# Fused row sums, batched small vector operations and narrower semaphore waits in an attention plus mixture-of-experts kernel

### Which function is being tuned?

```python
L_q = exterior(q1, q2)          # 6 products p1[i]*p2[j] - p1[j]*p2[i] for 16 heads,
L_k = exterior(k1, k2)          # divided by their norm
JL_k = L_k @ _J6.T
attn = softmax(where(causal, einsum('bqhc,bkhc->bhqk', L_q, JL_k) * 6**-0.5, -inf))
v = (x @ W_v + b_v).reshape(B, T, H, 64)
out = einsum('bhqk,bkhd->bqhd', attn, v).reshape(B, T, D) @ W_o + b_o
x = layernorm(x + out)
...
scores = softmax(x @ w_router)              # top 2 of 8 experts, renormalised: comb
h = silu(einsum('td,edh->eth', x, w_gate)) * einsum('td,edh->eth', x, w_up)   # 1408 wide
y = einsum('etd,te->td', einsum('eth,ehd->etd', h, w_down), comb)
x = layernorm(x + y)
```

### Which lines change?

Four things are changed. `ext_front` writes its twelve products to twelve slots, with one `drain` behind all of them and one behind the six subtractions, and sums the six squares by five additions instead of a `reduce_sum`. `vmm` and `qmm` wait for the count of `xt` that their own tile left, where they waited for the latest count emitted. In the layer norm of block B the two `reduce_sum` go; their sums are taken by `accum_out` of the residual addition and of the squaring. The same is done in the layer norm of block D, where the last expert's accumulation into `acc` also gives the row sum.

```diff
                 def tile_prep(idx, src_ap, row0, xT_list, xT_slot, xT_free):
...
                     P.emit("vector", lambda v: v.drain(), inc="xt")
+                    xt_count[idx] = P.val("xt")
...
                     for c, (i, j) in enumerate(PAIRS):
-                        P.emit("vector", lambda v, i=i, j=j: v.tensor_mul(
-                            prodA[:], kk_sb[:, o1 + i: o1 + 64: 4], kk_sb[:, o2 + j: o2 + 64: 4]))
-                        P.emit("vector", lambda v, i=i, j=j: v.tensor_mul(
-                            prodB[:], kk_sb[:, o1 + j: o1 + 64: 4], kk_sb[:, o2 + i: o2 + 64: 4]))
-                        P.emit("vector", lambda v: v.drain())
+                        P.emit("vector", lambda v, i=i, j=j, c=c: v.tensor_mul(
+                            prodAll[:, 2 * c, :], kk_sb[:, o1 + i: o1 + 64: 4], kk_sb[:, o2 + j: o2 + 64: 4]))
+                        P.emit("vector", lambda v, i=i, j=j, c=c: v.tensor_mul(
+                            prodAll[:, 2 * c + 1, :], kk_sb[:, o1 + j: o1 + 64: 4], kk_sb[:, o2 + i: o2 + 64: 4]))
+                    P.emit("vector", lambda v: v.drain())
+                    for c in range(C6):
                         P.emit("vector", lambda v, c=c, lb=lb: v.tensor_tensor(
-                            Lraw[lb][:, :, c], prodA[:], prodB[:], ALU.subtract))
-                        P.emit("vector", lambda v: v.drain())
+                            Lraw[lb][:, :, c], prodAll[:, 2 * c, :], prodAll[:, 2 * c + 1, :], ALU.subtract))
+                    P.emit("vector", lambda v: v.drain())
...
-                    P.emit("vector", lambda v: v.reduce_sum(ssb[:], Lsq[:], axis=AX.X))
+                    for k in range(3):
+                        P.emit("vector", lambda v, k=k: v.tensor_add(
+                            sst[:, k, :], Lsq[:, :, 2 * k], Lsq[:, :, 2 * k + 1]))
                     P.emit("vector", lambda v: v.drain())
-                    P.emit("vector", lambda v: v.tensor_scalar_max(ssb[:], ssb[:], 1e-24))
+                    P.emit("vector", lambda v: v.tensor_add(sst[:, 0, :], sst[:, 0, :], sst[:, 1, :]))
+                    P.emit("vector", lambda v: v.drain())
+                    P.emit("vector", lambda v: v.tensor_add(sst[:, 1, :], sst[:, 0, :], sst[:, 2, :]))
+                    P.emit("vector", lambda v: v.drain())
+                    P.emit("vector", lambda v: v.tensor_scalar_max(ssb[:], sst[:, 1, :], 1e-24))
...
                     P.emit("tensor", vmm,
-                           waits=[("xt", P.val("xt")), ("ss", kt - 1), ("wA", W_SETUP)], inc="mmv")
+                           waits=[("xt", xt_count[kt]), ("ss", kt - 1), ("wA", W_SETUP)], inc="mmv")
...
                     P.emit("tensor", qmm,
-                           waits=[("xt", P.val("xt")), ("ss", NKT + s_ - 1), ("wA", W_SETUP)], inc="mmv")
+                           waits=[("xt", xt_count[NKT + 2 * s_ + 1]), ("ss", NKT + s_ - 1), ("wA", W_SETUP)], inc="mmv")
...
-                        P.emit("vector", lambda v: v.tensor_tensor(y1b_t[:], y1a_t[:], xqr_t[:], ALU.add))
+                        P.emit("vector", lambda v: v.scalar_tensor_tensor(
+                            y1b_t[:], y1a_t[:], 1.0, xqr_t[:], ALU.mult, ALU.add, accum_out=stq[:, 0:1]))
                         P.emit("vector", lambda v: v.drain(), inc="y1a")
                         Y1A = P.val("y1a")
-                        P.emit("vector", lambda v: v.reduce_sum(stq[:, 0:1], y1b_t[:], axis=AX.X))
-                        P.emit("vector", lambda v: v.drain())
...
-                        P.emit("vector", lambda v: v.tensor_tensor(y1b_t[:], y1a_t[:], y1a_t[:], ALU.mult))
-                        P.emit("vector", lambda v: v.drain())
-                        P.emit("vector", lambda v: v.reduce_sum(stq[:, 1:2], y1b_t[:], axis=AX.X))
+                        P.emit("vector", lambda v: v.scalar_tensor_tensor(
+                            y1b_t[:], y1a_t[:], 1.0, y1a_t[:], ALU.mult, ALU.mult, accum_out=stq[:, 1:2]))
...
+                    if e == NE - 1:
+                        P.emit("vector", lambda v, e=e, t=t: v.scalar_tensor_tensor(
+                            acc_t[:, t, :], pD[:], comb_t[:, t, e:e + 1], acc_t[:, t, :],
+                            ALU.mult, ALU.add, accum_out=st2[:, 0:1]),
+                            waits=[("dmm", P.val("dmm"))])
...
-                        P.emit("vector", lambda v, t=t: v.reduce_sum(st2[:, 0:1], acc_t[:, t, :], axis=AX.X),
...
-                        P.emit("vector", lambda v: v.tensor_tensor(sq2[:], xc2[:], xc2[:], ALU.mult))
-                        P.emit("vector", lambda v: v.drain())
-                        P.emit("vector", lambda v: v.reduce_sum(st2[:, 1:2], sq2[:], axis=AX.X))
+                        P.emit("vector", lambda v: v.scalar_tensor_tensor(
+                            sq2[:], xc2[:], 1.0, xc2[:], ALU.mult, ALU.mult, accum_out=st2[:, 1:2]))
```

More of the change, by code:

```diff
@@ L149, in build_program @@
                 Lsq = sbA("Lsq", [128, H, C6], F32)
-                prodA = sbA("prodA", [128, H], F32)
-                prodB = sbA("prodB", [128, H], F32)
+                prodAll = sbA("prodAll", [128, 12, H], F32)
+                sst = sbA("sst", [128, 3, H], F32)
                 ssb = sbA("ssb", [128, H], F32)
@@ L197, in build_program @@
                 P.emit("vector", lambda v: v.drain())
+                xt_count = {}
                 def tile_prep(idx, src_ap, row0, xT_list, xT_slot, xT_free):
@@ L786, in build_program @@
                            inc="dmm")
[L787 to L790, removed]
+                    if e == NE - 1:
[3 more added lines that the diff above has]
+                            waits=[("dmm", P.val("dmm"))])
+                    else:
+                        P.emit("vector", lambda v, e=e, t=t: v.scalar_tensor_tensor(
+                            acc_t[:, t, :], pD[:], comb_t[:, t, e:e + 1], acc_t[:, t, :],
+                            ALU.mult, ALU.add),
+                            waits=[("dmm", P.val("dmm"))])
                     P.emit("vector", lambda v: v.drain(), inc="acc")
@@ L793, in build_program @@
                         ob = t % 2
-                        P.emit("vector", lambda v, t=t: v.reduce_sum(st2[:, 0:1], acc_t[:, t, :], axis=AX.X),
+                        P.emit("vector", lambda v: v.tensor_scalar(st2[:, 0:1], st2[:, 0:1], 1.0 / D, None, ALU.mult),
                                waits=[("acc", P.val("acc"))])
-                        P.emit("vector", lambda v: v.drain())
-                        P.emit("vector", lambda v: v.tensor_scalar(st2[:, 0:1], st2[:, 0:1], 1.0 / D, None, ALU.mult))
                         P.emit("vector", lambda v: v.drain())
```

### What did one profiled run look like?

One profiled execution on the slowest core, in us unless ns is written; L12 is line 12 of the kernel. 1 busy time (PEld: TensorE's weight loads), 2 busy tenths in 40 slices (PEclk: granted clock), 3 DMA queues, 4 the chain that ended last, 5 costly groups with the idle time before them and its releaser, 6 DMA issues. The chain is left out here.

```text
span 4674.3 us, 49665 instructions; the slowest of 8 cores (4662.1 to 4674.3 us)
## 1 busy us (share of the span) xinstructions
PE 3351.7 (72%) x14468; PEld 1306.4 (28%) x14468; DVE 1288.8 (28%) x3254; ACT 947.0 (20%) x1940; POOL 95.1 (2%) x42
## 2 busy tenths in 40 slices
PE   3433432264785788488884889989897989898896
PEld 1211222111111111111112334434343434343342
DVE  2444444324214211511114111121211212122127
ACT  0000000131451555166650101101010101011010
POOL 0000000000000000000000000000000000000000
PEclk8666655555555555555555899999999999999998
DMA  3000112200000000000003451331505151514101
GB/s 66 28 27 28 32 50 64 57 1 16 5 1 16 5 1 1 21 1 1 1 5 35 49 50 26 31 44 13 62 1 57 19 50 26 50 25 46 30 10 63
DMA packets 215022, 129.87 MB, mean 28 GB/s; under 512 B 188640, under 2 KB 188640, under 8 KB 214768
## 3 DMA queue, kind: packets, MB, share of 16 engines
q0 software_dynamic: 200944, 76.35, 14.3%
q1 hardware_dynamic: 13824, 50.34, 3.3%
HBM read 192.51 MB, written 8.39 MB: 43 GB/s over the span
## 5 line engine op out<-in xcount | busy, mean ns | idle before, releaser
L779 PE MATMUL pD<-wd_sb,ht 128*128 128x512 bf16 x2816 | 639.5, 383 | 213.6 <-DVEq L791 205.1
L478 PE MATMUL pAV<-PT,Vs 128*65 128x512 bf16 (+3 forms) x1280 | 624.9, 564 | 88.2 <-DVEq L467 42.7
L457 ACT ACTIVATE PT<-pS 128x512 bf16<-128x512 f32 (+3 forms) x1280 | 612.8, 531 | 367.6 <-PE pS L447 351.9
L760 PE MATMUL pU<-xfT,wu_sb 128*128 128x512 bf16 x2816 | 666.9, 380 | 25.6 <-DMA wu_sb<-w_up 25.6
L750 PE MATMUL pG<-xfT,wg_sb 128*128 128x512 bf16 x2816 | 667.7, 380 | 1.0 <-DVEq L729 1.0
L766 ACT ACTIVATE sG<-pG 128x512 bf16<-128x512 f32 x352 | 210.2, 597 | 1751.2 <-PE pG L750 1751.2
L769 DVE TENSOR_TENSOR ht<-sG,pU 128x512 bf16<-128x512 bf16 x352 | 242.0, 687 | 1000.5 <-PE pU L760 1000.5
L779 PEld LDWEIGHTS pD<-wd_sb,ht 128*128 128x128 bf16 x2816 | 269.0, 98 | 584.2 <-issue 288.2
L760 PEld LDWEIGHTS pU<-xfT,wu_sb 128*128 128x128 bf16 x2816 | 275.8, 98 | 359.4 <-issue 28.1
L750 PEld LDWEIGHTS pG<-xfT,wg_sb 128*128 128x128 bf16 x2816 | 276.0, 98 | 335.2 <-issue 4.5
L447 PE MATMUL pS<-LQT,JLKT 6*128 6x512 bf16 (+3 forms) x1280 | 357.5, 537 | 4.9 <-ACT PT L457 2.7
(11 more groups left out here) (110 smaller groups left out, 1383.3 us busy)
## 6 DMA issues: line engine op xcount, KB each, us to landing
wg_sb<-w_gate POOLq DMA_DIRECT2D x8, 2816.0 KB, 26.7
wu_sb<-w_up POOLq DMA_DIRECT2D x8, 2816.0 KB, 25.9
wd_sb<-w_down POOLq DMA_DIRECT2D x8, 2816.0 KB, 19.7
xa<-x_kv SPq DMA_DIRECT2D x32, 512.0 KB, 3.6
xa<-xq SPq DMA_DIRECT2D x16, 512.0 KB, 3.6
xa<-xq_prev SPq DMA_DIRECT2D x16, 512.0 KB, 3.7
xqr<-xq SPq DMA_DIRECT2D x16, 512.0 KB, 3.6
out_q<-outst SPq DMA_DIRECT2D x16, 512.0 KB, 2.7
```

What stands on the lines that cost most here:

```text
L457: P.emit("scalar", lambda s, sb=sb, off=off, pslot=pslot, ncols=ncols: s.activation(PT[pslot][:, 0:ncols], pS[sb][:, off:512], AF.Exp, bia ...
L478: return te.matmul(pAV[hb][:, off:512], Vs[:, kc, h, :], PT[pslot][:, 0:ncols], start=(kc == 0), stop=(kc == K - 1))
L760: ins = te.matmul(pU[gi][:], wu_sb[:, hc * 8 + dc, :], xfT[:, dc, tc * 512:(tc + 1) * 512], start=(dc == 0), stop=(dc == 7))
L779: ins = te.matmul(pD[:, nb * 512:(nb + 1) * 512], ht_sb[:, hc, t * 128:(t + 1) * 128], wd_sb[:, hc, nb * 512:(nb + 1) * 512], start=(hc == ...
```

### How long did it take before?

| what | value |
|---|---|
| time before, fastest of 4 runs | 4676.1 us |
| time before, median of 4 runs (highest 5018.69 us) | 4771.31 us |
| the profiled execution's own time, and its span | 4675.93 us, 4674.3 us |
| span, PE busy, PEld busy, DVE busy, ACT busy | 4674.3, 3351.7, 1306.4, 1288.8, 947.0 us |
| 0 to 600 us (key tiles): PE busy, DVE busy, granted clock | 232.18 us, 231.40 us, 0.70 |
| 600 to 900 us (query tiles for the most part): PE, DVE, clock | 86.30 us, 140.15 us, 0.52 |
| 2150 to 4500 us (block D for the most part): PE, DVE, clock | 2040.41 us, 476.01 us, 0.91 |
| 4500 to 4675 us: PE, DVE, clock | 121.12 us, 112.62 us, 0.91 |

### What was expected?

Where the change acts, a serial chain through VectorE, not TensorE throughput, was taken to bound the kernel. Block A 79, block B 41 and last expert 25 us sum to 145 off 4676 us; predicted 4530 us, range 4490 to 4590.

### Did it help?

Change in run time: -4.1%.

The kernel after takes 4483.04 us, the one before 4676.46 us (medians); the ratio is 0.959, 95% interval 0.9578 to 0.9601. Some executions of every kernel ran several per cent longer at a lower granted clock on part of the chip; all comparisons here leave out the executions, or the part of the chip, that this touched.

The account below looks back on a forecast made before the run.

Parts of the forecast that it names:

- the price of the wait: Block A, projection after transposes: narrower wait frees it only of the 0.69 us xT copy, 0.75 us with drain.
- Batched products: Block A, ext_front: fewer drains save 1.55 us, adds replacing the reduction give back about 0.65; 0.9 us net a tile.
- The forecast's way to end slower: Accumulation doubles 48 fused operations (59 us) and block A's matmuls fall from clock 0.70 to 0.5 (93 us): 4683 us.
- Layer norms: Block B: two reductions, 1.3 us each with drains, go from 16 tiles: 41 us, if accumulating costs what plain does.
- The forecast's other condition for ending slower: Layer norms and last expert: accumulation doubles the 48 fused operations, giving back 59 us.
- Last expert: Block D: tile goes from 8.19 us to a 6.66 us bound by down products and accumulation; 25 us saved.

### Why the forecast had the mechanism right and the size wrong

**The direction and the mechanism were right.** The main cause of the 193 us (ratio 0.959) is that the change shortens a serial chain through VectorE at three places: 125 us in the key and query tiles of block A, 37 in the layer norms of the attention block, 31 behind the last expert, by the stages of the two traces. The expert products up to the last expert, 2005 us, did not change. With the old layer norms alone put back the kernel took 4551.1 us, with the old products alone 4533.8 us, with the old waits alone 4537.2 us, against 4483.0 with all four changes.

**The step that failed: the price of the wait.** The projection (`vmm` in key tiles, `qmm` in query tiles) no longer waits for VectorE's copy of the next tile into `xT`. The forecast saw rightly that TensorE's list still puts the next tile's transposes ahead of the projection, so that only this copy is taken off the chain. It priced this at 0.75 us a tile, the copy's duration and its drain. The gap between transposes and projection shrank by 1.41 us in key tiles and 1.45 in query tiles, because a dependency that goes from TensorE to VectorE and back costs more than the VectorE operation between: the copy started 0.18 us after the transposes' end, and the projection 0.39 us after the copy's end; without the dependency the projection even starts 0.15 to 0.20 us before the transposes' modelled end. With the old waits and the copy cut from 0.69 to 0.22 us, 0.79 us of the gap stayed, and in query tiles the time followed the gap exactly (15.18 to 14.72 us a tile, 13.79 with no such wait). Over 31 key and 16 query tiles the gaps make 67 us where 36 were forecast: 31 of the 48 us that were missed. Putting the old waits back alone cost 54 us and not 67, since the projection of a key tile then became 0.40 us shorter.

**Batched products: a smaller miss.** Forecast 0.9 us a tile, measured 1.09 between the same two VectorE operations (4.44 us before from the first product to the clamp of the sum, 3.35 after), and 1.1 from the tile's start to the transposes of `ext_back`. The products and subtractions take 2.07 us where 2.2 were forecast, the additions give back 0.62. That is 10 us of the miss; with the old products alone put back the kernel lost 51 us where 43 were forecast. The operations grew from 18 products and subtractions with one reduction to the same 18 with five additions, and the stretch became faster: ten of the `drain` instructions in VectorE's list went from among the products (two came with the additions), and independent operations start 0.10 us apart instead of 0.25 behind a `drain`. The Trainium skill, page "VectorE: DVE Perf Modes", section "Rules for kernel authors", says of chained operations to minimise their number and not the semaphores, since a drain comes regardless. This trace differs for independent operations of 128 x 16: they last 0.18 us and start 0.10 us apart, and taking out `drain` instructions was worth more than four operations that came in.

**The clock: it shifted gains about in key tiles.** The forecast's way to end slower had the matmuls of block A fall from a granted clock of 0.70 to 0.5. They did not: in key tiles the granted clock averages 0.67 before and 0.71 after, 100 to 500 us. But a projection there starts at 0.50 (1.2 GHz) and the clock rises to 1.00 (2.4 GHz) during it, so its length depends on where the rise falls. Of the 1.42 us by which the old waits lengthened the gap in a key tile, the projection returned 0.40; with the copy cut to 0.22 us it took back all of the 0.46 us that were saved, and the tile stayed at 17.07 us. In query tiles the clock stays at 0.50, and the savings arrived (the wait 1.39 us of 1.46, the batching 1.13 of 1.11, the short copy 0.46 of 0.47). Between before and after the projection differs by 0.15 us a key tile only, 5 us; but undoing the wait or the batching alone cost 54 or 51 us, where both together are worth 125. The Trainium skill, page "TensorE: Matmul & The Clock Gate", section "What's actually happening", says that the throttled state is the default and that activity releases it; the rise during each key tile's projection agrees.

**Layer norms: right.** 41 us were forecast for the layer norm of the attention block on the condition that an accumulating operation costs what the plain one does. It does: 1.23 us beside 1.23, and 0.08 for the read of the sum. From the residual addition to the scaling a tile's chain became 2.58 us shorter, which is 41 us for 16 tiles; the stage gave 37, and where the other 4 went was not traced. The forecast's other condition for ending slower, that accumulation doubles the operation, did not come true. The Trainium skill, page "Vector Engine (DVE) Microarchitecture Reference", section "Points that are easy to get wrong", says that two sources in SBUF that are not bfloat16 halve the throughput of such an operation (`scalar_tensor_tensor`). This trace shows no halving against the plain addition of the same shape: with both sources float32 and the sum taken along it lasts 1.23 us, as the addition does.

**Last expert: right in kind.** Before, VectorE set the 8.19 us of a tile. The forecast had the limit move from VectorE to down products plus accumulation, at 6.66 us a tile. It moved there, at 6.48 us (4.91 us of matmuls, 1.28 of accumulation, the rest between them), and the stage gave 31 us where 25 were forecast: the 6.66 was a mean over all experts, and the first tiles before had taken up to 9.4 us. That the two layer norms together came so near (68 us measured by putting them back, 66 forecast) is in part luck, for the two misses cancel.

**What paced the key tiles with one change undone.** With the old waits, with the old waits and the copy cut short, and with the old products, key tiles take 11.6, 11.1 and 11.3 us outside the projection, and yet 17.06 or 17.07 us in all. In each of the three the granted clock rises once a tile, 17.07 us from one rise to the next (200 to 520 us, on every core that the lower clock did not touch). A shorter chain only moved the projection's start against the rise: with the old waits it lies 2.5 to 3.1 us ahead of it, with the copy cut short as well 3.4 to 4.1 us. So the tile there kept step with the clock's rises and not with the chain.

**Not settled.** What fixes the distance between the rises no run shows. The part of 5 us before the first key tile is no more than the cores of one kernel differ there (43.3 to 47.2 us before) and is not ascribed.

### What carries over to other kernels?

Price a dependency that crosses engines and comes back by the gap on the waiting engine, from the end of its last instruction to the start of the next, and not by the duration of the operation between; here that is 1.41 to 1.45 us against 0.69. Look for waits on the latest count of a semaphore where an earlier count is enough, and for drains between operations that don't read each other. Where TensorE's clock rises in the midst of the stage, a shorter chain can be eaten by a longer matmul block: take the price of a step from a stretch in which the clock stays at one level.

### What was not expected of the hardware?

A chain that is 0.47 us shorter can leave the time where it was: with the old waits, the key tile takes 17.07 us with the copy cut to 0.22 us as with the full one of 0.69, the projection 5.96 us instead of 5.50. Once risen, the granted clock outlives the work: in the run with the old waits, whose projection ended at 420.73 us, it was still 1.00 from 424.0 to 424.6 us with TensorE idle, and 0.50 from 425.2 us on; TensorE's next matmuls came at 427.56 us.
